# A decoder kernel: the first unit's maxima by bf16 folds, an fp8 maximum by transposes, scaling on ScalarE

### What does this kernel compute?

```python
# both cross attentions: 8 heads of 32, queries from x, 1601 keys
attn = jnp.einsum('bhnd,bhmd->bhnm', q, k) * scale
attn = jax.nn.softmax(attn, axis=-1)
x = jnp.einsum('bhnm,bhmd->bhnd', attn, v)
...
def quant_fp8(x):
    amax = jnp.max(jnp.abs(x)).astype(jnp.float32)
    scale = jnp.minimum(FP8_MAX / jnp.maximum(amax, 1e-12), FP8_MAX)
    x_fp8 = jnp.clip(x * scale, -FP8_MAX, FP8_MAX).astype(jnp.float8_e4m3fn)
    return (x_fp8, 1.0 / scale)
w_fp8, w_scale = quant_fp8(weight)
x_fp8, x_scale = quant_fp8(x2d)
acc = jnp.matmul(x_fp8.astype(jnp.float32), w_fp8.astype(jnp.float32).T)
out2d = (acc * (x_scale * w_scale) + bias).astype(jnp.bfloat16)
```

### Which lines change?

In unit 0 ScalarE now copies three chunks of four to SBUF, as bf16, into a ring of nine places; all chunks are 404 columns wide and overlap a little. VectorE folds copies 2 and 3 together, copy 1 with the fourth chunk in PSUM, both results, then that result's two halves, and reduces the remaining 202 columns per head. The first attention's extra rows of pair 0 move four chunks later. The denominators' copy moves from the end of the third block to its middle. In the fp8 stage the maximum over partitions is found by a transpose to one row, a reduction, a copy along the row and a transpose back; ScalarE scales all four pieces in place; VectorE does every final subtraction, and the clip from above is dropped.

```diff
--- before.py
+++ after.py
@@ -1170,7 +1170,7 @@
         place = g.xnT[:, :, :].rearrange("p k t -> p (k t)")
         o_norm = place[:, HPC * GROUP:(HPC + HALVES) * GROUP].rearrange("p (h q) -> p h q", q=GROUP)
         den, rden = (place[:, (HPC + HALVES + i) * GROUP:(HPC + HALVES + i + 1) * GROUP] for i in range(2))
-        copied, taken = sem("copied"), sem("taken")
+        copied, taken, folded = sem("copied"), sem("taken"), sem("folded")
         cleared, filled, freed, top_step, top_ready = (
             sem("cleared"), sem("filled"), sem("freed"), sem("top_step"), sem("top_ready"))
         scored, exped, weighed, added = sem("scored"), sem("exped"), sem("weighed"), sem("added")
@@ -1199,7 +1199,8 @@
         for v in range(NU + 2):
             if v == 0:
                 chunks = [[("chunk", v, pair, qt, c) for qt in range(QT) for c in range(CHUNKS)] for pair in range(2)]
-                items = chunks[0] + chunks[1][:3] + [("rows", v, 0)] + chunks[1][3:]
+                ROWS_AFTER = 2 * CHUNKS - 1 if QT > 2 else CHUNKS - 1
+                items = chunks[0] + chunks[1][:ROWS_AFTER] + [("rows", v, 0)] + chunks[1][ROWS_AFTER:]
                 for i, item in enumerate(items):
                     slots[v, i * (NK - 1) // len(items)]["end"].append(item)
                 slots[v, NK - 1]["end"].append(("rows", v, 1))
@@ -1214,7 +1215,7 @@
         ring = {at: [item for place in PLACES for item in places[place]] for at, places in slots.items()}
 
         def is_copied(item):
-            return item[0] == "chunk" and item[1] == 0 and item[4] % 2 == 0
+            return item[0] == "chunk" and item[1] == 0 and item[4] < CHUNKS - 1
 
 
         release, counts, copies_upto = [], {freed: 0, copied: 0}, []
@@ -1230,16 +1231,18 @@
                 copies_upto.append(counts[copied])
         copies = [(n, item) for (v, k), items in ring.items() for n, item in enumerate(items, begins[v, k]) if is_copied(item)]
 
-        COPIES, COPY_WIDTH = 4, CHUNK_EDGES[1]
+        FIRST_WIDTH, COPIES = 4 * (-(-CHUNK_EDGES[1] // 4)), 3 * (CHUNKS - 1)
 
         def copy_place(j):
-            return probs[:, j % COPIES, :, :].rearrange("p h q -> p (h q)")[:, 0:2 * COPY_WIDTH].rearrange("p (h c) -> p h c", h=2)
+            flat = probs[:, :, :, :].rearrange("p s h q -> p (s h q)")
+            return flat[:, j % COPIES * FIRST_WIDTH:(j % COPIES + 1) * FIRST_WIDTH].bitcast(BF16).rearrange("p (h c) -> p h c", h=2)
 
         def chunk_of(item):
 
             c0, c1 = CHUNK_EDGES[item[4]], CHUNK_EDGES[item[4] + 1]
-            if item[1] == 0 and item[4] % 2 == 1:
-                c0 = c1 - (CHUNK_EDGES[item[4]] - CHUNK_EDGES[item[4] - 1])
+            if item[1] == 0:
+                c0 = min(c0, S - FIRST_WIDTH)
+                return c0, FIRST_WIDTH
             return c0, c1 - c0
         out_at = [begins[b + 2, END["out"]] + len(slots[b + 2, END["out"]]["values"] + slots[b + 2, END["out"]]["scores"]) - 1
                   for b in range(NU)]
@@ -1417,9 +1420,8 @@
                 act.wait_ge(filled, n + 1)
 
                 if j >= COPIES:
-                    act.wait_ge(taken, j - COPIES + 1)
-                width = chunk_of(item)[1]
-                act.copy(copy_place(j)[:, :, 0:width], pair_banks(n)[:, :, 0:width]).then_inc(copied, 1)
+                    act.wait_ge(taken, (j - COPIES) // (CHUNKS - 1) + 1)
+                act.copy(copy_place(j), pair_banks(n)[:, :, 0:FIRST_WIDTH]).then_inc(copied, 1)
             for b in range(NU):
                 for k in range(NK):
                     at = b * NK + k
@@ -1431,10 +1433,10 @@
                             act.wait_ge(added, at - PROBS + 1)
                         act.activation(probs[0:rows, at % PROBS, i * TOGETHER:(i + 1) * TOGETHER, :].rearrange("p h q -> p (h q)"),
                                        score_place(n)[0:rows, :], ACT.Exp).then_inc(exped, 1)
+                        if k == LAG and b >= 1 and i == SCORES // 2 - 1:
+                            keep_den(b - 1)
                     if k == LAG - 1 and b >= 1:
                         keep_o(b - 1)
-                    if k == LAG and b >= 1:
-                        keep_den(b - 1)
             keep_o(NU - 1)
             keep_den(NU - 1)
 
@@ -1448,9 +1450,9 @@
                 n = 2 * v + pair
                 dve.wait_ge(*release[last])
                 if v == 0:
-                    dve.wait_ge(taken, (pair + 1) * QT * CHUNKS // 2)
+                    dve.wait_ge(taken, (pair + 1) * QT)
                 found = tops[:, pair, :, :, :].rearrange("p t h c -> p (t h) c")
-                dve.tensor_reduce(neg_top[:, pair, :, :].rearrange("p t h -> p (t h)"), found[:, :, 1:CHUNKS:2] if v == 0 else found,
+                dve.tensor_reduce(neg_top[:, pair, :, :].rearrange("p t h -> p (t h)"), found[:, :, CHUNKS - 1:CHUNKS] if v == 0 else found,
                                   AX_X, ALU.max, negate=True).then_inc(top_step, 1)
                 dve.wait_ge(top_step, 2 * n + 1)
                 dve.tensor_scalar(top_parts[:, pair, :, :, 0], neg_top[:, pair, :, :], 1.0 / TOP_UNIT, None, ALU.mult
@@ -1469,14 +1471,21 @@
                     width = chunk_of(item)[1]
                     if unit == 0:
 
+                        group = pair * QT + qt
+                        first, second, third = (copy_place(group * (CHUNKS - 1) + i) for i in range(CHUNKS - 1))
+                        FOLDS = 3
                         dve.wait_ge(copied, copies_upto[n])
-                        copy = copy_place(copies_upto[n] - 1)[:, :, 0:width]
-                        for h in range(2):
-                            op = dve.tensor_tensor_scan(copy[:, h, :], out[:, h, 0:width], copy[:, h, :], LOWEST, ALU.max, ALU.max)
-                        op.then_inc(freed, 1)
-
+                        dve.tensor_tensor(second, second, third, ALU.max).then_inc(folded, 1)
+                        dve.tensor_tensor(first, out[:, :, 0:width], first, ALU.max).then_inc(freed, 1)
+
+                        dve.wait_ge(folded, FOLDS * group + 1)
                         dve.wait_ge(*release[n])
-                        dve.tensor_copy(tops[:, pair, qt, :, c], copy[:, :, width - 1]).then_inc(taken, 1)
+                        dve.tensor_tensor(first, first, second, ALU.max).then_inc(folded, 1)
+                        dve.wait_ge(folded, FOLDS * group + 2)
+                        dve.tensor_tensor(second[:, :, 0:width // 2], first[:, :, 0:width // 2], first[:, :, width // 2:width],
+                                          ALU.max).then_inc(folded, 1)
+                        dve.wait_ge(folded, FOLDS * group + 3)
+                        dve.tensor_reduce(tops[:, pair, qt, :, c], second[:, :, 0:width // 2], AX_X, ALU.max).then_inc(taken, 1)
                     else:
                         dve.tensor_reduce(tops[:, pair, qt, :, c], out[:, :, 0:width], AX_X, ALU.max).then_inc(freed, 1)
                     if (qt, c) == (QT - 1, CHUNKS - 1):
@@ -1676,6 +1685,14 @@
             lambda: dve.tensor_tensor(q, v, m, ALU.subtract)]
 
 
+def fp8_rounding_of_scaled(dve, v, m, q):
+
+    return [lambda: dve.tensor_scalar(m.bitcast(I32), v.bitcast(I32), EXPONENT, None, ALU.bitwise_and),
+            lambda: dve.tensor_scalar(m, m, FP8_LEAST, ROUND_3, ALU.max, ALU.mult),
+            lambda: dve.scalar_tensor_tensor(v, v, -FP8_MAX, m, ALU.max, ALU.add),
+            lambda: dve.tensor_tensor(q, v, m, ALU.subtract)]
+
+
 def feed_forward_fp8(nc, g, w):
 
 
@@ -1695,10 +1712,10 @@
         magic = sb("magic", [P, NT * C])
         xq = sb("xq", [P, NT, C], BF16)
         xqT = sb("xqT", [P, KC, T], BF16)
-        amax, amax_all, scale = sb("amax", [P, 1]), sb("amax_all", [P, 1]), sb("scale", [P, 1])
+        amax, amax_row, scale = sb("amax", [P, 1]), sb("amax_row", [1, P]), sb("scale", [P, 1])
         unscale = sb("unscale", [P, 2])
         lin = sb("lin", [P, 4, C], BF16)
-        amax_ready, amax_reduced, dstep = sem("amax_ready"), sem("amax_reduced"), sem("dstep")
+        amax_ready, amax_turned, amax_spread, dstep = sem("amax_ready"), sem("amax_turned"), sem("amax_spread"), sem("dstep")
         scaled, cut, powered, lifted = sem("scaled"), sem("cut"), sem("powered"), sem("lifted")
         turned, kept, projected, lin_ready, x_done = (
             sem("turned"), sem("kept"), sem("projected"), sem("lin_ready"), sem("x_done"))
@@ -1707,7 +1724,8 @@
 
         pieces = [(xn[:, 4 * q * C:4 * (q + 1) * C], magic[:, 4 * q * C:4 * (q + 1) * C],
                    xq[:, 4 * q:4 * q + 4, :].rearrange("p t n -> p (t n)")) for q in range(NT // 4)]
-        BY_POOL = (1, 2)
+        amax_turn = g.bank[0]
+        SCALE_STEP = 5
         rounded = [sem(f"rounded_{q}") for q in range(NT // 4)]
         turn_bank = [g.bank[4 + i].bitcast(BF16) for i in (0, 1, 3)]
         block = ctx.enter_context(nc.Block())
@@ -1719,14 +1737,7 @@
         @block.gpsimd
         def _(pool):
 
-            pool.wait_ge(amax_ready, 1)
```

(34 more changed lines are left out.)

### What did one profiled run look like?

How to read it: one execution, slowest core, us unless ns; L and a number is a source line. 1 busy time by engine, 2 the same in 40 slices (tenths; PEclk the granted TensorE clock), 3 DMA queues, 4 the chain that set the end, 5 groups by cost and what they waited for, 6 DMA issues and landing times. The chain is left out here.

```text
span 1428.7 us, 23017 instructions; the slowest of 8 cores (1412.7 to 1428.7 us)
## 1 busy us (share of the span) xinstructions
PE 1142.8 (80%) x9024; PEld 518.3 (36%) x9024; DVE 1092.3 (76%) x1435; ACT 823.3 (58%) x1425; POOL 530.2 (37%) x318
## 2 busy tenths in 40 slices
PE   5678788678675696599999999992599999995584
PEld 2222132132131152122232222331367777774153
DVE  4889999999998866867788887856766666553874
ACT  3587678667756434355666666670167655552272
POOL 0989989989999912000000000012400000002002
PEclk9899789799787787578999999995799999998596
DMA  6254354552555328200000000000011110003400
GB/s 169 75 126 112 97 125 101 122 129 80 132 132 141 91 61 183 46 1 1 2 2 2 1 2 2 2 2 12 21 45 34 36 47 5 9 9 60 114 3 7
DMA packets 51989, 83.60 MB, mean 59 GB/s; under 512 B 10552, under 2 KB 31690, under 8 KB 51882
## 3 DMA queue, kind: packets, MB, share of 16 engines
q1 hardware_dynamic: 49786, 82.13, 23.5%
q10 hardware_dynamic: 2096, 0.01, 0.1%
HBM read 60.19 MB, written 6.20 MB: 46 GB/s over the span
## 5 line engine op out<-in xcount | busy, mean ns | idle before, releaser
L1432 ACT ACTIVATE xa_att_probs<-psum 128x512 f32<-128x512 f32 (+1 forms) x468 | 256.5, 595 | 164.1 <-PE psum L1345 162.1
L788 DVE TENSOR_TENSOR_SCAN ssm_h<-psum,ssm_state,ssm_dbx 128x512 f32<-128x512 f32 x256 | 307.4, 1262 | 20.1 <-ACT psum L669 8.4
L556 POOL TENSOR_TENSOR ssm_dbx<-ssm_u,ssm_rows 128x1024 f32<-128x1024 f32 x128 | 299.7, 2367 | 12.2 <-DVE ssm_h L788 8.5
L1481 DVE TENSOR_REDUCE xa_att_tops<-psum 128x2 f32<-128x802 f32 (+1 forms) x240 | 223.9, 982 | 66.7 <-PE psum L1301 65.9
L906 PE MATMUL psum<-ssm_h,ssm_sum_states 128*64 128x512 f32 x512 | 178.0, 748 | 89.0 <-DVE ssm_h L797 65.0
L669 ACT ACTIVATE psum<-ssm_delta,ssm_a_neg 128x512 f32<-128x512 f32 x256 | 172.3, 686 | 88.8 <-DVE ssm_h L788 88.2
L1522 POOL TENSOR_TENSOR xnT<-xnT 128x512 f32<-128x512 f32 (+1 forms) x10 | 11.7, 1167 | 460.5 <-DVE xnT L1512 460.5
L1345 PE MATMUL psum<-xa_qs,xa_ks 128*32 128x512 f16 (+1 forms) x2040 | 158.6, 377 | 4.4 <-DVE xa_qs L1487 4.1
L1367 PE MATMUL psum<-xa_att_probs,xa_att_ones 128*32 128x512 f32 (+3 forms) x1040 | 131.9, 574 | 5.1 <-ACT xnT L1414 5.1
L564 POOL TENSOR_TENSOR ssm_h<-ssm_h,ssm_rows 128x1024 f32<-128x1024 f32 (+1 forms) x64 | 120.9, 1889 | 3.6 <-ACT ssm_state L682 3.5
L906 PEld LDWEIGHTS psum<-ssm_h,ssm_sum_states 128*64 128x64 f32 x512 | 39.3, 159 | 218.3 <-DVE ssm_h L797 88.8
(11 more groups left out here) (277 smaller groups left out, 1830.8 us busy)
## 6 DMA issues: line engine op xcount, KB each, us to landing
ssm_rows<-ssm_bc_rows SPq DMA_DIRECT2D x128, 256.0 KB, 4.3
ssm_delta<-early SPq DMA_DIRECT2D x28, 256.0 KB, 4.2
ssm_u<-early SPq DMA_DIRECT2D x28, 256.0 KB, 5.9
xa_qs<-xa_q_scratch SPq DMA_DIRECT2D x12, 256.0 KB, 11.3
xa_ks<-xa_k_scratch SPq DMA_DIRECT2D x3, 800.5 KB
xa_ks<-context_keys_scratch SPq DMA_DIRECT2D x3, 800.5 KB, 11.5
X<-in_x SPq DMA_DIRECT2D x4, 512.0 KB, 13.4
early<-in_ctx_t SPq DMA_DIRECT2D x2, 800.5 KB, 7.6
```

The source lines that it names most:

```text
L556: pool.tensor_tensor(dbx[:, s % 2, i:i + 2, :], u[:, half, i:i + 2, :], rows[:, s % ROWS, 0:1, :].to_broadcast([P, 2, W]), ALU.mult).then_ ...
L788: dve.tensor_tensor_scan(h[:, s % HS, i, :], da_bank[(s * ND + i) % DA][:, :], dbx[:, s % 2, i, :], state[:, at:at + 1], ALU.mult, ALU.add ...
L1432: act.activation(probs[0:rows, at % PROBS, i * TOGETHER:(i + 1) * TOGETHER, :].rearrange("p h q -> p (h q)"), score_place(n)[0:rows, :], A ...
L1481: dve.tensor_reduce(tops[:, pair, qt, :, c], out[:, :, 0:width], AX_X, ALU.max).then_inc(freed, 1)
```

### How long did it take before?

| | before |
|---|---|
| time, median of 3 (range) | 1419.47 us (1418.61 to 1420.43) |
| the profiled execution's own time | 1430.49 us |
| its span, slowest core (all cores) | 1428.7 us (1412.7 to 1428.7) |
| PE, DVE, ACT, POOL busy | 80%, 76%, 58%, 37% |

### What happened to the run time?

Change in run time: -1.5%.

| | before | after |
|---|---|---|
| time, median | 1419.95 us | 1399.95 us |
| ratio of the times, 95% interval | | 0.9854 [0.984, 0.9867] |
| the profiled execution's own time | 1430.49 us | 1398.79 us |
| its span, slowest core (all cores) | 1428.7 us (1412.7 to 1428.7) | 1397.0 us (1393.3 to 1397.0) |

The change saves 20 us, as predicted (1400 us). The two profiled slowest cores don't compare well: two cores of before (4 and 5) had a granted clock of 0.83 of full speed from 610 to 690 us, where the other six had 1.00, and lost about 8 us there.

The account below looks back on a forecast made before the run. VectorE or a wait was taken to bound each of three touched stages; savings of 8 + 3 + 7.5 + 2 = 20 us gave 1400 us, with 1392 to 1411 us holding it 8 times in 10.

Parts of the forecast that it names:

- First unit: First attention's first unit: folds of bf16 copies replace VectorE's scans, eight groups give 9.7 - 1.5 = 8 us.
- the group of "about 2.75 us": First unit: four chunks on VectorE, 3.97 us before, take about 2.75 us if two-input bf16 folds run at twice f32 rate.
- The condition of the forecast: First unit on VectorE: two-input bf16 folds run at twice the f32 rate, which no row showed.
- that case: First unit on VectorE: bf16 folds not at twice the f32 rate, a group takes 3.8 us.
- Second attention: Second attention's first unit: its four groups gain 3 us from the same folds.
- Fp8 stage: From maximum to unscaling: unscaling starts near 999 instead of 1006.7, 7.5 us gained in all.
- its two halves: Fp8 stage: replacing GpSimd's reduction gains 3 us; then four pieces at 3.7 us each take 14.8 us until unscaling.
- Denominators' copy: Attention blocks: moved half a block ahead, the copy hides TensorE's 5.1 us of waits but delays exponentials, gaining 2 us.
- delayed exponentials: Attention blocks: the moved denominators' copy delays exponentials, leaving 2 us gained of 5.1 us of waits.
- a lower granted clock in the denser blocks: Attention blocks: TensorE's granted clock may take some gain back; a loss of 4% over 360 us costs 14 us.
- Its way to slower: First units and attention: full-rate bf16 folds together with a lower granted clock, about 1423 us; chance of slower 0.02.
- neither of its conditions: Full-rate bf16 folds (1 us lost in the first units) and a lower granted clock in attention (4% costs 14 us).

### Why was the prediction right in its total?

The prediction was 1400 us, from four terms: 8 us in the first attention's first unit, 3 us in the second attention's, 7.5 us in the fp8 stage and 2 us for the denominators' copy. The kernel took 1399.95 us, ratio 0.9854 [0.984, 0.9867]. Only one term was sized right; two were too large by 4.8 us together and one too small by 4.3 us. That they cancelled is luck.

**The main cause of the 20 us** is that three stretches on the critical path became shorter, one after the other, and none gave anything back: 7.4 us from the fp8 stage's maximum to its first unscaling (26.3 to 18.9 us), 5.8 us in the first attention's blocks (307.0 to 301.2 us from the first unit's sum to the eighth's), and 5.5 us in its first unit (36.4 to 30.9 us). The second attention adds 0.7 us in its first unit and 0.5 us at its one change of unit, which makes 19.9. Each part put alone into the old kernel gave its own stretch and left the other two where they were.

**First unit: the mechanism right, the term mis-sized (8 predicted, 5.5 measured).** VectorE stayed the limit and ScalarE's three copies (2.30 us a group) stayed below it, as forecast. The step that failed is the group of "about 2.75 us". It took 3.09 (the old scans 3.97). The forecast halved the whole f32 time for 16-bit folds, while only the part that grows with the columns halves: 808 columns take 1.00 us in f32 and 0.58 in bf16, 404 columns 0.58 and 0.37. The half-width reduction took 0.57 us whatever the type, where 0.48 was taken. Eight groups save 8 x 0.88 = 7.0 us, less 1.5 for the later start. The condition of the forecast, that such folds run about twice as fast, was right and decisive: with copies and folds in f32 the stretch took 39.4 us and a group 4.14, where the forecast had 3.8 for that case. The Trainium skill, VectorE: DVE Perf Modes, in its perf-mode tier table, puts `tensor_tensor` at twice the speed for bf16 in SBUF and at single speed for fp32 or PSUM operands. By that table, the trace agrees: 0.58 us against 1.00 us, and 0.99 us for the fold that reads PSUM. In its section on the TRN2 errata the same page of the Trainium skill gives (N + 151) / 0.96 ns for an fp32 `tensor_tensor`; for 808 columns that is 999 ns (1.00 us in the trace), and with 404 cycles for 808 packed columns 578 ns by estimate (0.57 to 0.58).

**Second attention: the term failed (3 predicted, 0.7 measured).** Its first unit has four groups, not eight, so its four savings of 0.88 us (3.5 us) must pay the later start, 1.5 us, alone. Another 0.6 us went to TensorE, which waits in its own order for pair 0's maximum before it fills the next chunk: with those rows moved four chunks later the stretch fell from 19.4 to 18.8 us. And 0.5 us or more went to one fold of two SBUF inputs that began while GpSimd added a bias. On core 0 it took 1.13 us in place of 0.57, on seven of the eight cores 1.03 to 1.65 us. On the eighth (core 4) GpSimd's addition fell beside a fold that reads PSUM, which kept its 0.99 us, and that core had the shortest stretch, 18.6 us against 19.1 to 19.7. The scans of the old kernel kept their 0.97 us beside the same addition. Core 0:

```profile
1293.88 1.26 POOL L1538 TENSOR_TENSOR x_own<-x_own,xa_proj_b 128x512 f32<-128x512 f32 x1 [6.16 <-DMA xa_proj_b<-in_proj_b]
1293.96 0.58 DVE L1488 TENSOR_REDUCE xa_att_tops<-xa_att_probs 128x2 f32<-128x404 bf16 x1
...
1294.45 1.13 DVE L1478 TENSOR_TENSOR xa_att_probs<-xa_att_probs 128x808 bf16<-128x808 bf16 x1
```

**Fp8 stage: right in sum (7.5 predicted, 7.4 measured), with its two halves a little off.** Replacing GpSimd's reduction gained 2.3 us (5.9 to 3.5 us from maximum to scale) where 3 was said. Two transposes with a reduction and a copy between took 2.6 us, not 1.5 (for which the forecast had no row), of which the copy of 127 numbers took 0.82 us and ended as GpSimd's operation beside it did. What the forecast missed in the old kernel is why the reduction was late at all: on GpSimd the reduction itself takes 0.38 us, and before it that engine stands for 7 us without a recorded cause, and again before the next `tensor_tensor`. The first gap begins at the end of GpSimd's last operation, 2.6 us before the maximum is ready (965.24 us), so the reduction starts 4.5 us after that. The timeline of GpSimd before:

```profile
962.58 0.10 POOL L2188 MEMSET pb_emb<- 1x16 f32 x1
969.78 0.38 POOL L1723 PARTITION_ALL_REDUCE f_amax_all<-f_amax  x1 [7.10 <-issue]
970.04 0.49 POOL L2206 CAST pb_parts<-pb_diagonals 16x376 bf16<-16x376 f32 x1
977.59 1.43 POOL L2208 TENSOR_TENSOR pb_rest<-pb_diagonals,pb_parts 16x376 f32<-16x376 f32 x1 [7.05 <-issue]
```

After the change the same small operations follow one another from 956.38 us on. The Trainium skill, GPSIMD Engine Reference, Instruction dispatch, says that the first call of a freshly loaded kernel pays a load of about 6 us that no instruction shows. The trace has 7.10 and 7.05 us on core 0, and 6.6 to 8.0 us on all eight. The second gap stands before a `tensor_tensor`, an operation that GpSimd had run without such a gap at 961.73 us, ahead of the reduction. That these gaps are such loads wasn't tried by itself.

From the scale to the unscaling 20.4 us became 15.3. Of these 5.1 us, 2.0 come from the fact that the large subtractions left GpSimd: with two of them put back there the stretch took 17.4 us. The other 3 us were not taken apart by a run, but the timelines divide them. About 1.2 us come with the scaling: its four passes are gone from VectorE (2.5 us by estimate, from start to start where nothing holds them), and VectorE waits about 1.4 us more than before for ScalarE to scale the first two pieces. The remaining 1.8 us come from the second gap. In the old kernel it pushed small operations of GpSimd (up to 1.4 us each) into the rounding, where they held VectorE's passes: two scaling passes took 2.29 us in place of 1.41, and the pass behind them stood until a small operation and then the large subtraction had ended, of which the small one cost about 0.8 us. In the new kernel the small ones are over by 959.35 us, before the rounding begins at 960.03. The timeline of the old kernel:

```profile
971.04 1.41 DVE L1672 TENSOR_SCALAR xn<-xn,f_scale 128x1024 f32<-128x1024 f32 x2
...
978.18 2.29 DVE L1672 TENSOR_SCALAR xn<-xn,f_scale 128x1024 f32<-128x1024 f32 x2
...
980.00 1.22 POOL L2212 TENSOR_TENSOR pb_parts<-pb_rest,pb_parts 16x376 bf16<-16x376 f32 x1
980.39 4.28 DVE L1673 TENSOR_SCALAR f_magic<-xn 128x1024 int32<-128x1024 int32 x2
981.18 2.33 POOL L1729 TENSOR_TENSOR f_xq<-xn,f_magic 128x1024 bf16<-128x1024 f32 x1
```

**Denominators' copy: the term failed (2 predicted, 6.3 measured: 5.8 in the first attention, 0.5 in the second).** The forecast read 5.1 us of waits and then took 3 off for delayed exponentials, a price for which it had no row. Nothing was to be taken off: with the copy between them, two pairs of exponentials began 1.45 us apart, as without it, and TensorE went on without a gap. And the recorded wait was too small a measure. A wait of 0.59 us stood where the weighing and the denominators' matmuls began 1.62 us apart, against 0.86 us without it: 0.76 us. The idle time is counted from the modelled end of the last matmul, the stall from where the next could have begun. So a unit went from 46.0 to 45.2 us, and the recorded wait from 5.1 to 0.3 us in all.

**The clock.** The forecast feared a lower granted clock in the denser blocks. (Its way to slower comes to 1425 us by its own terms, not 1423, and neither of its conditions came true.) After the change TensorE had 1.00 of full speed (the 2.4 GHz level) from 780 to 940 us, as before, and the maxima's stretch stayed at 0.50 (1.2 GHz) in both kernels. What differs from core to core is how the clock comes back after that stretch, and it differs in the old kernel as much.

### What carries over to other kernels?

When VectorE is the limit, ask what a narrower type does to the operation that stays, and price it as a fixed part plus a part per column: only the latter halves. A recorded wait of TensorE before a pipelined matmul is a lower bound of the stall, since the matmul before would have overlapped the next; measure from start to start. Work given to GpSimd beside VectorE is only free if VectorE's operations don't have to wait for it: here two subtractions of 1.2 us, given away, cost 2.0 us more than they saved. Look also at what a late small operation on GpSimd meets on VectorE: here that was 1.8 us.

### What did the runs show of the hardware?

- VectorE isn't slowed in proportion while GpSimd runs a two-input operation: some of its operations end only 0.44 to 1.08 us after GpSimd's, somewhat less than their own time (two 0.64 us passes took 3.44 us, a 1.22 us subtraction 3.24 us, a 0.57 us fold 1.13 us), while a subtraction that was already running (1.22 us), a reduction of one input (0.58 us) and a fold with one input in PSUM (0.99 us) kept their times. The Trainium skill, GPSIMD Engine Reference, Key points, says that GpSimd shares its SBUF interfaces with VectorE and contends with operations that have two SBUF inputs or run in a 2-port mode. By that rule the trace agrees on which operations were held. GpSimd waits in turn: its subtraction of 1024 columns took 2.33 us where VectorE's operation was being held as it began, and 3.25 us where a VectorE operation of two inputs was running and had 1.05 us to go.
- In the old kernel GpSimd stood for about 7 us before a 0.38 us reduction over partitions, and again before the first `tensor_tensor` after it, on all eight cores (6.6 to 8.0 us); a type conversion between the two followed at once.
- After a stretch at a granted clock of 0.50, six cores had 1.00 from 610 us on and two cores 0.83 as a mean over the next 80 us, in the same execution of the same program; on those two the attention's blocks took 386 to 388 us in place of 377 to 380.
